# Four argument steps on GpSimd and the score copies on ScalarE, in a fused attention stage

## What was changed

GpSimd makes the arguments of steps 8, 12, 18 and 24 with its own tensor_scalar instructions, and ScalarE takes the tanh of a whole buffer in every step. The copies of the turned exponentials (`weights`) move from VectorE to ScalarE, at other steps. GpSimd's norm roots are called between its argument steps.

```diff
-    BIASED = (8, 15, 17, 24)
-    args_before = lambda step: step - sum(b < step for b in BIASED)
-    arg, th, used = sig("arg", CS - len(BIASED)), sig("th", CS), sig("used", CS)
+    POOLED = (8, 12, 18, 24)
+    PROJ_ROOTS, ROUTE_ROOT = ((0, 2, 3), 2)
+    args_before = lambda step: step - sum(b < step for b in POOLED)
+    arg, pooled, th, used = sig("arg", CS - len(POOLED)), sig("pooled", len(POOLED)), sig("th", CS), sig("used", CS)
...
-    LATE_EXP, LATE_TURN, LATE_W, ATTEND, ATTENDED = 2, 3, 9, 5, 12
+    LATE_EXP, LATE_TURN, LATE_W, ATTEND, ATTENDED = 2, 3, 5, 6, 12
-    TURN_S, EARLY_W = KS + 5, 27
-    LAST_TURN, LAST_W, LAST_ATTEND, LAST_ATTENDED = 2, 5, 3, 9
+    TURN_S, EARLY_W = KS + 5, 24
+    LAST_TURN, LAST_W, LAST_ATTEND, LAST_ATTENDED = 2, 3, 3, 9
...
         def _(pool):
-            for i in range(1, PAIRS):
-                norm.gpsimd(pool, i - 1)
+            def arguments(n, i, step):
+                if n * CS + step >= NBUF:
+                    pool.wait_ge(used.sem, used.at(n, step - NBUF + 1))
+                for cc in range(CG):
+                    last = nc.gpsimd.tensor_scalar(ARG(n, step)[:, cc, :], KU[:, i * T:(i + 1) * T], query(n, step, cc), 1.0, ALU.add, ALU.mult)
+                last.then_inc(pooled.sem, 1)
+
             for n in range(COUNT):
-                if n == COUNT - 1:
-                    norm_c.gpsimd(pool, 0)
-                norm2.gpsimd(pool, n)
+                if n and n % NC_ == 0:
+                    pool.wait_ge(kq_sb.sem, kq_sb.at(n // NC_ - 1, 2))
+                for k, step in enumerate(POOLED):
+                    if n == 0 and k in PROJ_ROOTS:
+                        norm.gpsimd(pool, PROJ_ROOTS.index(k))
+                    if n and k == ROUTE_ROOT:
+                        norm2.gpsimd(pool, n - 1)
+                    arguments(n, n // NC_, step)
+            norm_c.gpsimd(pool, 0)
+            norm2.gpsimd(pool, LAST)
...
         def _(dve):
             def arguments(n, i, step):
-                if step in BIASED:
+                if step in POOLED:
                     return
...
-            def weights(n, g):
-                dve.wait_ge(tr_ps.sem, tr_ps.at(n, g + 1))
-                nc.vector.tensor_copy(ET[:, :, g * P:(g + 1) * P], m.bank[2][:, :].rearrange("p (j r) -> p j r", j=NC_)).then_inc(et.sem, 1)
...
         def _(act):
+            def weights(n, g):
+                act.wait_ge(tr_ps.sem, tr_ps.at(n, g + 1))
+                if n and g == 0:
+                    act.wait_ge(o_ps.sem, o_ps.at(n - 1, 1))
+                nc.scalar.copy(ET[:, :, g * P:(g + 1) * P], m.bank[2][:, :].rearrange("p (j r) -> p j r", j=NC_)).then_inc(et.sem, 1)
...
             def tanh(n, i, step):
-                if step in BIASED:
-                    if n * CS + step >= NBUF:
-                        act.wait_ge(used.sem, used.at(n, step - NBUF + 1))
-                    for cc in range(CG):
-                        last = nc.scalar.activation(ARG(n, step)[:, cc, :], KU[:, i * T:(i + 1) * T], ACT.Tanh, bias=query(n, step, cc))
+                if step in POOLED:
+                    act.wait_ge(pooled.sem, pooled.at(n, POOLED.index(step) + 1))
                 else:
                     act.wait_ge(arg.sem, arg.at(n, args_before(step) + 1))
-                    last = nc.scalar.activation(ARG(n, step), ARG(n, step), ACT.Tanh)
-                last.then_inc(th.sem, 1)
+                nc.scalar.activation(ARG(n, step), ARG(n, step), ACT.Tanh).then_inc(th.sem, 1)
...
+                    if has(n, 1) and step == (LATE_W if attention else LAST_W):
+                        weights(n - 1, 1)
+                    if attention and step == EARLY_W:
+                        weights(n, 0)
```

More of the change, by code:

```diff
@@ L2645, in iteration @@
                             project(k + 1, step - PROJ[k])
-                    if before is not None and step == (LATE_W if attention else LAST_W):
-                        weights(n - 1, 1)
                     if before is not None and step == (ATTENDED if attention else LAST_ATTENDED):
@@ L2650, in iteration @@
                     if attention:
-                        if step == EARLY_W:
-                            weights(n, 0)
                         arguments(n, i, step)
```

## What the kernel has to compute

```python
def _L2_attn_ref(x, Wx, Wt, bt, Wa, ba):
    k = x @ Wx                                             # 64 channels
    q = x @ Wt
    h = jnp.tanh(q[:, :, None, :] + k[:, None, :, :] + bt)  # every query with every key
    e = jnp.exp(jnp.einsum('bijq,qo->bij', h, Wa) + ba[0])
    s = jnp.sum(e, axis=-1, keepdims=True)
    a = e / (s + EPS)
    return jnp.einsum('bij,bjd->bid', a, x)
```

## Where the time went without the edit

| | |
|---|---|
| median of 3 executions | 2173.7 us (2173.5 to 2176.3) |
| the profiled execution, its own time | 2174.78 us |
| its span | 2173.0 us |
| busy in the span: PE, DVE, ACT, POOL | 1809.0, 1739.1, 1300.7, 302.5 us |
| mean granted TensorE clock | 0.922 |
| L2540 DVE TENSOR_SCALAR 128x512, KM and aa_args buffers | 489.6 us (x1196), 244.8 us (x596) |
| L2721 ACT ACTIVATE 128x512 into KM | 116.5 us (x172), mean 871 ns |
| L609 ACT COPY 128x512 from PSUM | x32, mean 593 ns |
| L1044 POOL MEMSET 128x512 | x4, mean 524 ns |

### One profiled run, no edit

One profiled execution on the slowest core, in us unless ns is written; L12 is line 12 of the kernel. 1 busy time (PEld: TensorE's weight loads), 2 busy tenths in 40 slices (PEclk: granted clock), 3 DMA queues, 4 the chain that ended last, 5 costly groups with the idle time before them and its releaser, 6 DMA issues.

```text
span 2173.0 us, 31530 instructions
## 1 busy us (share of the span) xinstructions
PE 1809.0 (83%) x11836; PEld 943.3 (43%) x11836; DVE 1739.1 (80%) x4785; ACT 1300.7 (60%) x1355; POOL 302.5 (14%) x360
## 2 busy tenths in 40 slices
PE   6998998898766679999999999999999989764930
PEld 3565755676421124444344444344444464433620
DVE  3677558677777789999999999999999989893632
ACT  1222122232236999999999999999999821110410
POOL 6000012010343000000000000000000000056046
PEclk9899999897778999999999999999999999876965
DMA  5501000000001200000000000000000010012832
GB/s 157 206 1 40 1 18 12 4 1 1 1 0 38 74 1 1 1 1 1 1 1 1 1 1 1 1 1 1 1 1 1 1 78 1 0 71 68 230 98 76
DMA packets 45799, 64.97 MB, mean 30 GB/s; under 512 B 7744, under 2 KB 35920, under 8 KB 44880
## 3 DMA queue, kind: packets, MB, share of 16 engines
q1 hardware_dynamic: 39472, 48.25, 6.8%
q0 software_dynamic: 6176, 14.71, 2.4%
HBM read 37.77 MB, written 23.07 MB: 28 GB/s over the span
## 4 chain that ended last, share of the span: by engine, by line
ACT 46%; PE 8%; POOL 5%; issue 4%; DVE 4%; DMA 0%; POOLq 0%; DVEq 0%
ACT KM L2724 23%; ACT aa_args_and_rf_wgu L2724 12%; ACT KM L2721 5%; POOL KM L2069 3%; POOL queues L2043 3%; ACT ST L2714 2%; ACT aa_args_and_rf_wgu L2721 2%; PE bank L2360 2%; PE bank_pair L1914 1%; ACT t512a L2686 1%; PE bank L2351 1%; PE bank_pair L2372 1%; DVE big L1804 1%; PE bank L2829 1%; PE bank_pair L1923 0%
## 5 line engine op out<-in xcount | busy, mean ns | idle before, releaser
L2724 ACT ACTIVATE KM<-KM 128x2048 f32<-128x2048 f32 x299 | 582.5, 2060 | 8.0 <-DVE KM L2540 8.0
L2540 DVE TENSOR_SCALAR KM<-big 128x512 f32<-128x512 f32 x1196 | 489.6, 485 | 16.8 <-PE bank L2875 10.7
L2875 PE MATMUL bank<-KM,w_a_wa 128*32 128x512 f32 x2736 | 366.7, 611 | 69.0 <-ACT KM L2724 50.8
L204 POOL TENSOR_TENSOR nrstd<-nrstd,minus_half 128x4 f32<-128x4 f32 (+1 forms) x80 | 78.5, 1005 | 1629.2 <-DVE nrstd L181 1629.0
L2724 ACT ACTIVATE aa_args_and_rf_wgu<-aa_args_and_rf_wgu 128x2048 f32<-128x2048 f32 x149 | 298.7, 2061 | 1.5 <-DVE aa_args_and_rf_wgu L2540 1.5
L2540 DVE TENSOR_SCALAR aa_args_and_rf_wgu<-big 128x512 f32<-128x512 f32 x596 | 244.8, 485 | 1.3 <-PE bank L2875 0.8
L2875 PE MATMUL bank<-aa_args_and_rf_wgu,w_a_wa 128*32 128x512 f32 x1360 | 182.4, 612 | 29.5 <-ACT aa_args_and_rf_wgu L2724 21.0
L2829 PEld LDWEIGHTS bank<-rf_wd,ST 128*128 128x128 f32 x992 | 120.4, 191 | 98.2 <-issue 85.7
L2875 PEld LDWEIGHTS bank<-KM,w_a_wa 128*32 128x32 f32 x2736 | 55.3, 108 | 206.1 <-ACT KM L2724 107.8
L2846 PE MATMUL bank_pair<-XT,aa_args_and_rf_wgu 128*128 128x256 f32 x512 | 142.9, 403 | 1.0 <-DVE ST L2612 1.0
L2829 PE MATMUL bank<-rf_wd,ST 128*128 128x128 f32 x992 | 142.8, 287 | 0.4 <-DVE h L2627 0.3
(11 more groups left out here) (446 smaller groups left out, 2899.8 us busy)
## 6 DMA issues: line engine op xcount, KB each, us to landing
queues<-zeros SPq DMA_DIRECT2D x1, 8192.0 KB, 24.0
KM<-queues SPq DMA_DIRECT2D x32, 256.0 KB, 3.9
results<-KM SPq DMA_DIRECT2D x32, 256.0 KB, 3.9
aa_args_and_rf_wgu<-in_w SPq DMA_DIRECT2D x1, 4096.0 KB, 13.7
mf_tv<-in_task_W SPq DMA_DIRECT2D x1, 2048.0 KB, 9.3
la_v<-in_task_W SPq DMA_DIRECT2D x1, 2048.0 KB, 8.8
big<-XN SPq DMA_DIRECT2D x8, 256.0 KB, 2.6
aa_args_and_rf_wgu<-in_wgu SPq DMA_DIRECT2D x1, 2048.0 KB, 8.3
```

Of the source, the lines that this page charges most:

```text
L204: self.nc.gpsimd.tensor_tensor(self.m.nrstd[s][:, 0:self.tiles], self.m.nrstd[s][:, 0:self.tiles], self.m.minus_half[:, 0:self.tiles], ALU ...
L2540: last = nc.vector.tensor_scalar(ARG(n, step)[:, cc, :], KU[:, i * T:(i + 1) * T], q, None, ALU.add)
L2724: last = nc.scalar.activation(ARG(n, step), ARG(n, step), ACT.Tanh)
L2875: last = nc.tensor.matmul(m.bank[g][32 * cc:32 * cc + 32, :], w["a_wa"][:, 30 - 2 * k:62 - 2 * k], ARG(n, step)[:, cc, :], start=k == 0, s ...
```

## Timing with the edit

Slower: a run takes 0.53% more time than it did.

| | before | after |
|---|---|---|
| median of 7 executions each, us | 2176.1 (2169.0 to 2183.4) | 2189.3 (2184.1 to 2193.7) |
| ratio | | 1.0053, 95% interval 1.0033 to 1.0073 |
| the profiled execution, its span | 2173.0 | 2182.3 |
| busy DVE, ACT, POOL in the span | 1739.1, 1300.7, 302.5 | 1772.2, 1278.2, 573.7 |

The account below looks back on a forecast made before the run. VectorE, held by GpSimd's adds, was to bound the attention stage at 69.3 us per tile where ScalarE had set about 65: 4.3 us more per tile, 69 us less a little, giving 2232 us, between 2149 and 2305.

Parts of the forecast that it names:

- What ScalarE's work becomes: Attention stage, per tile: four biased steps become full-buffer tanh, 2.6 us less; two copies of 0.59 us added; 1.4 us less.
- The gain of a change with no side effects: Attention stage: if nothing else moved, ScalarE's saving over the tiles, 16 x 1.4 = 22 us less.
- That GpSimd holds VectorE: Attention stage: VectorE stands still for a whole GpSimd instruction, as an earlier stage's 128x128 tensor_scalar did, 333 to 1322 ns.
- How much it holds: Attention stage: sixteen GpSimd adds of 0.65 us, argument adds filling about 70% of it, make VectorE wait 7.3 us per tile.
- The forecast product: VectorE's waiting per attention tile: 16 adds x 0.65 us x 0.7 share of argument adds = 7.3 us.
- the strongest way to the other side: GpSimd's adds mostly meet VectorE instructions reading PSUM, waiting under 2 us per tile: 2152 us; chance of faster 0.30.
- That VectorE then sets the tile by its work alone: Attention stage: VectorE's tile, about 62 us plus waiting, becomes 69.3 us and bounds the stage, 4.3 us more per tile.
- The copies: Two 128x512 copies out of PSUM per attention tile: 0.59 us each more on ScalarE, 1.3 us less on VectorE.

## Afterwards

### Why the direction was right and the size wrong

**The main cause.** The change takes 1.4 us of work per tile from ScalarE, which had set the tile, but GpSimd's adds hold VectorE, which has the argument adds of the other 28 steps to make. VectorE's work went from 63.0 to 65.0 us per tile although two copies of 0.6 us had left it. It then came late to one handover, where ScalarE's exponential at step 20 needs what VectorE makes at step 23, and ScalarE stood idle for 1.36 us there and 0.72 us elsewhere. The sum closes: 65.36 - 1.4 + 2.1 = 66.0 us per tile, 11 us if taken for all 16 tiles, and the first tile lost some more; 13 us were measured (2176.1 to 2189.3). With GpSimd's adds left out the kernel took 2164.0 us, so they cost 25 us; with nearly the same busy time on GpSimd but operations of 128x2 it took 2170.1, at 64.56 us per tile instead of 66.03.

**What ScalarE's work becomes: right, in part by luck.** The prediction made four full-buffer tanh out of four biased steps (2.6 us less), with two copies (0.59 us each, 0.47 measured), and came to about 64 us of work; the trace has 63.95. The copies were put 0.24 us too high per tile, and the 32 tanh take 57.9 us up to the next start where 32 of 1.80 would be 57.6; the two errors cancel. The gain of a change with no side effects was put at 22 us. With the adds left out it was 12, since 0.72 us per tile stayed idle before a gate tanh that waits for TensorE. That idle time is absent with the copies alone moved to ScalarE. With the copies back at their old steps and GpSimd's adds kept, 0.3 us of it are left, and 0.3 appear before another copy; whether the copies' new steps cause the rest was not tried by itself.

**That GpSimd holds VectorE: right.** It was read from an earlier stage of the kernel before, where VectorE's tensor_scalar of 128x128 took 333 ns alone and 1322 beside GpSimd. In the attention stage an add of VectorE takes up to 914 ns where 501 was the maximum. The Trainium skill says the same in "SBUF — State Buffer", section "Who interferes with whom": VectorE in a two-port mode and GpSimd exclude each other for a whole instruction, and a VectorE instruction with two SBUF inputs contends with GpSimd's reads. The trace agrees: the router's subtraction with two SBUF inputs went from 161 to 536 ns, and the multiply of 128x1024 with one input in PSUM took 1.14 us up to the next start beside GpSimd's adds, as before.

**How much it holds: the step that failed.** The prediction was "VectorE waits 16 x 0.65 x 0.7 = 7.3 us per tile, its tile is 69.3 us", 58 us in all. GpSimd's add was well sized (683 ns at its shortest, estimated 0.65). But VectorE lost 3.2 us against the run with no adds on GpSimd, not 7.3: 2.4 us on six of its 112 adds, about 0.40 each, and the rest on three kinds of small operations. The forecast product stands for 11.2 holds of 0.65 us. Three things were missed. First, an add of GpSimd that meets a long run of VectorE's adds is itself the one that waits, up to 2.9 us, in two of the four groups of a tile until the run ends. Second, some then run beside VectorE's multiplies with an input in PSUM and hold nothing, which the prediction had named as the strongest way to the other side. Third, when the two alternate, VectorE's add takes about 0.83 us instead of 0.40 up to the next start: it loses 0.43 and not a whole GpSimd add. The share of time that VectorE spends in adds (0.7) is thus no measure of how often it is held.

**That VectorE then sets the tile by its work alone: nearly, and the direction was in part luck.** VectorE had 65.0 us of work and 1.0 idle, of which about 0.4 are gaps that no run lost and 0.6 a wait for ScalarE's gate tanh. With the router's exponential moved from step 20 to 22, all adds in place, the kernel took 2173.6 us, 0.3% less than before: the size of the loss, and even its sign, hung on one step. The prediction had no term for the order in which the engines hand over. And with half of GpSimd's adds VectorE's work was 63.0 us and the tile the 64.5 us of no adds: held time is free up to the room that VectorE has. That room is 2.3 us, its 2.7 us of idle time with no adds on GpSimd less the gaps. The 3.2 us of the change are 0.9 above it, and with the 0.6 us of waiting they make the 1.5 us that the adds cost per tile.

**The copies.** The prediction booked 1.2 us more on ScalarE and 1.3 less on VectorE. Alone, on the kernel before, they cost 19 us (2194.8). With the copies back on VectorE at their old steps, and GpSimd's adds kept, the kernel took 2178.2 us, within 0.3% of before and 11 less than the change. I had forecast 19 more than the change; but with the other steps GpSimd held three of VectorE's adds per tile in place of six.

### What to carry to other kernels

Before work goes to GpSimd beside a VectorE that streams SBUF to SBUF, compare the time that VectorE will be held with its idle time in one tile; here it cost nothing below that and was paid in full above. Estimate it from which instructions of the two programs meet rather than from busy shares: of 16 GpSimd adds per tile, six held an add of VectorE. When an engine loses its lead, look at the handovers that need it ahead: one call moved by two steps was worth 16 us here, more than the whole loss.

### What was new about the hardware

- GpSimd's tensor_scalar of 128x512 f32 takes 683 ns undisturbed, half of its two-input operation of that shape (1384).
- Beside a run of VectorE's adds it takes up to 2.9 us, and with the copies back on VectorE 3.6 us, as it waits for the end of the run. In other groups it got in between two consecutive adds, after 0.6 us; what decides is not known.
- Alternating, GpSimd's add takes 850 ns and VectorE's 830 ns up to the next start, where VectorE's alone takes 396.
- The root of 128x2 on GpSimd takes 873 ns in the kernel before, where it starts beside a multiply of VectorE with an input in PSUM, and 1131 ns in the change, where it starts inside a run of adds. It takes 1140 ns there with GpSimd's adds left out too, while powers of that size in place of the adds held VectorE by nothing measurable (61.9 us of work per tile with them and with neither).
- A copy of 128x512 out of PSUM takes 0.47 us up to the next start on ScalarE and 0.60 on VectorE.
